# Three query stacks, one buffer for a batch's tokens, wider mask spreads and another order of steps in a fused decoder layer

### What does this kernel compute?

```python
B, S, D = 4, 512, 128; context: 154 rows; 16 heads of 8; 8 experts, the best 2
def attn(x, gamma):                       # self-attention by distance
    sq = jnp.sum(x * x, axis=-1)
    dist_sq = jnp.maximum(sq[:, :, None] + sq[:, None, :] - 2.0 * einsum('bie,bje->bij', x, x), 0.0)
    return einsum('bij,bje->bie', softmax(-gamma * dist_sq), x)
def xattn(query, ctx):                    # 16 heads, ALiBi bias slopes[h] * (i - j)
    scores = q @ k.T / sqrt(8) + slopes * (i - j)
    return softmax(scores) @ v @ Wo.T + bo
def ffn(h):                               # mask: 1 for the two best experts of a token
    out = einsum('bse,ehd,bsd->bsh', mask, expert_w, h)
    return out + einsum('bse,eh->bsh', mask, expert_b)
x = x + attn(layernorm(x), gamma)
x = x + xattn(layernorm(x), ctx)
x = x + ffn(layernorm(x))
```

### What was edited?

- `qs` has three buffers (batch b uses stack b mod 3), so only batch 3 waits for an earlier batch, batch 0, before its stack is overwritten.
- `x1` and `x2` are gone. The sums go into `xs`, the batch's own input tile, of which there are four; `gather` and `wo` lose the waits that guarded the shared buffers.
- The spread matmul of the mask contracts over 128 rows instead of 8, with `sel` padded by zero rows (its load grows from 16 KB to 256 KB). `ind`, unused in this build, has no buffer.
- `ORDER` and `TURNS` are new for every engine: `gather:2.0` now stands among `maxima:0.x`, `maxima:2.x` begins before `scores:1.0`, and `experts:0.x` moves to after `values:2.9`. `WARM` has 38 fillers instead of 65.

```diff
 WARM = {
-    "y1T:0.0": 28, "sqT:0.0": 4, "probs:1.1": 3, "maxima:0.0": 5, "y2T:3.0": 22, "query:3.0": 2,
-    "maxima:2.0": 1,
+    "y1T:0.0": 28, "sqT:0.0": 4, "probs:1.0": 1, "probs:2.0": 2, "maxima:1.0": 3,
 }
...
-        sel = sb("sel", [E, E, P], BF16)
+        sel = sb("sel", [P, E, P], BF16)
...
-        x1 = two("x1", [P, T, D])
...
-        qs = two("qs", [P, PAIRS, S], BF16)
+        qs = [sb(f"qs{i}", [P, PAIRS, S], BF16) for i in range(STACKS)]
+        qs = [qs[b % STACKS] for b in range(B)]
...
-        x2 = two("x2", [P, T, D])
...
             def qin(b, k):
...
-                if b >= 2 and k == 0:
-                    sp.wait_ge(st_ps, ITEMS * (b - 1))
+                if b >= STACKS and k == 0:
+                    sp.wait_ge(st_ps, ITEMS * (b - STACKS + 1))
...
             def gather(b, p):
...
-                if b >= 2 and p == 0:
-                    dve.wait_ge(x2_ready, through(PARTS3, b - 2, PARTS3[b - 2] - 1))
                 for t in ts:
-                    last = v.scalar_tensor_tensor(out=x1[b][:, t, :], in0=at("self", b, p)[:, tile(t)], scalar=rd1[b][:, t:t + 1],
+                    last = v.scalar_tensor_tensor(out=xs[b][:, t, :], in0=at("self", b, p)[:, tile(t)], scalar=rd1[b][:, t:t + 1],
                                                   in1=xs[b][:, t, :], op0=ALU.mult, op1=ALU.add)
...
             def wo(b, p):
...
-                if b >= 2:
-                    dve.wait_ge(stored, ONE * sum(PARTS3[:b - 1]))
-                v.tensor_tensor(x2[b][:, ts.start:ts.stop, :], parts_of(at("wo", b, p)[:, ts.start * P:ts.stop * P]),
-                                x1[b][:, ts.start:ts.stop, :], ALU.add).then_inc(x2_ready, 1)
+                v.tensor_tensor(xs[b][:, ts.start:ts.stop, :], parts_of(at("wo", b, p)[:, ts.start * P:ts.stop * P]),
+                                xs[b][:, ts.start:ts.stop, :], ALU.add).then_inc(x2_ready, 1)
...
-                    last = mm(at("spread", b, k)[:, i * n:(i + 1) * n], sel[:, e + i, :], maskT16[b][0:E, c], start=True, stop=True)
+                    last = mm(at("spread", b, k)[:, i * n:(i + 1) * n], sel[:, e + i, :], maskT16[b][:, c], start=True, stop=True)
```

More of the change, by code:

```diff
@@ L87 @@
[L87 to L101, removed]
+        probs:0.0 soft:0.2 probs:0.1 dist:0.3 soft:0.3 probs:0.2 probs:0.3 keys:0.1 dist:1.0 dist:1.1 sqT:2.0
@@ new lines @@
+        y1T:2.0 y2T:0.0 query:0.0 dist:1.2 dist:1.3 soft:1.0 soft:1.1 probs:1.0 y2T:0.1 soft:1.2 query:0.1
+        probs:1.1 dist:2.0 sqT:3.0 probs:1.2 soft:1.3 dist:2.1 probs:1.3 dist:2.2 soft:2.0 soft:2.1 dist:2.3
+        soft:2.2 probs:2.0 y2T:1.0 y1T:3.0 soft:2.3 probs:2.1 query:1.0 y2T:1.1 probs:2.2 query:1.1 probs:2.3
+        dist:3.0 dist:3.1 dist:3.2 y2T:2.0 dist:3.3 soft:3.0 soft:3.1 probs:3.0 soft:3.2 query:2.0 soft:3.3
+        probs:3.1 mT:0.0 probs:3.2 y2T:2.1 query:2.1 probs:3.3 scores:0.0 scores:0.1 scores:0.2 scores:0.3
@@ new lines @@
+        scores:0.4 scores:0.5 scores:0.6 scores:0.7 scores:0.8 scores:0.9 scores:0.10 y2T:3.0 scores:0.11
+        scores:0.12 scores:0.13 scores:0.14 query:3.0 scores:0.15 mT:1.0 scores:0.16 values:0.0 scores:0.17
+        scores:0.18 scores:0.19 y2T:3.1 values:0.1 query:3.1 scores:1.0 scores:1.1 scores:1.2 scores:1.3
+        scores:1.4 scores:1.5 scores:1.6 scores:1.7 aoT:0.0 scores:1.8 scores:1.9 scores:1.10 scores:1.11
+        mT:2.0 scores:1.12 scores:1.13 scores:1.14 scores:1.15 values:1.0 scores:1.16 scores:1.17 scores:1.18
@@ new lines @@
+        scores:1.19 y3T:0.0 scores:2.0 values:1.1 scores:2.1 mT:2.1 scores:2.2 scores:2.3 scores:2.4 scores:2.5
+        scores:2.6 values:2.0 mask:0.0 scores:2.7 scores:2.8 scores:2.9 aoT:1.0 scores:2.10 scores:2.11
+        values:2.1 scores:2.12 mT:3.0 scores:2.13 scores:2.14 scores:2.15 scores:2.16 scores:2.17 values:2.2
+        scores:2.18 scores:2.19 y3T:1.0 scores:3.0 scores:3.1 scores:3.2 mT:3.1 values:2.3 aoT:2.0 scores:3.3
+        mask:1.0 scores:3.4 scores:3.5 scores:3.6 scores:3.7 scores:3.8 scores:3.9 aoT:2.1 scores:3.10
@@ L102 @@
+        values:3.0 scores:3.11 y3T:2.0 values:3.1 scores:3.12 scores:3.13 scores:3.14 scores:3.15 scores:3.16
+        scores:3.17 aoT:3.0 y3T:2.1 values:3.2 scores:3.18 scores:3.19 values:3.3 mask:2.0 aoT:3.1 mask:2.1
+        y3T:3.0 y3T:3.1 mask:3.0 mask:3.1
     """,
     "vector": """
-        setup:0.0 stats1:0.0 stats1:1.0 y1:0.0 stats1:2.0 stats1:3.0 k_zeros:0.0 dist:0.0 dist:0.1 y1:1.0
-        dist:0.2 dist:0.3 rowmax:0.0 keys:0.0 dist:1.0 gather:0.0 dist:1.1 key_values:0.0 dist:1.2 dist:1.3
@@ L106 @@
[L106 to L115, removed]
@@ L121 @@
[L121 to L125, removed]
+        setup:0.0 stats1:0.0 k_zeros:0.0 stats1:1.0 y1:0.0 stats1:2.0 stats1:3.0 dist:0.0 dist:0.1 y1:1.0
@@ new lines @@
+        dist:0.2 dist:0.3 rowmax:0.0 keys:0.0 dist:1.0 gather:0.0 dist:1.1 key_values:0.0 key_values:0.1 y2:0.0
+        y1:2.0 gather:0.1 dist:1.2 dist:1.3 rowmax:1.0 y2:0.1 split:0.0 keys:0.1 dist:2.0 dist:2.1 split:0.1
+        gather:1.0 dist:2.2 dist:2.3 key_values:0.2 y2:1.0 rowmax:2.0 gather:1.1 key_values:0.3 y1:3.0
+        maxima:0.0 maxima:0.1 y2:1.1 maxima:0.2 maxima:0.3 maxima:0.4 maxima:0.5 maxima:0.6 maxima:0.7
+        maxima:0.8 gather:2.0 maxima:0.9 maxima:0.10 dist:3.0 dist:3.1 maxima:0.11 y2:2.0 maxima:0.12 dist:3.2
@@ new lines @@
+        maxima:0.13 maxima:0.14 dist:3.3 maxima:0.15 rowmax:3.0 maxima:0.16 maxima:0.17 maxima:0.18 maxima:0.19
+        maxima:0.20 maxima:0.21 gather:2.1 mcat:0.0 tail_values:0.0 y2:2.1 maxima:1.0 maxima:1.1 maxima:1.2
+        maxima:1.3 maxima:1.4 maxima:1.5 maxima:1.6 gather:3.0 maxima:1.7 maxima:1.8 maxima:1.9 maxima:1.10
+        maxima:1.11 maxima:1.12 y2:3.0 maxima:1.13 maxima:1.14 maxima:1.15 maxima:1.16 maxima:1.17 maxima:1.18
+        maxima:1.19 maxima:1.20 maxima:1.21 mcat:1.0 gather:3.1 maxima:2.0 maxima:2.1 maxima:2.2 y2:3.1
@@ new lines @@
+        maxima:2.3 maxima:2.4 maxima:2.5 maxima:2.6 maxima:2.7 maxima:2.8 maxima:2.9 maxima:2.10 maxima:2.11
+        divide:0.0 divide:0.1 maxima:2.12 maxima:2.13 mcat:2.0 maxima:2.14 maxima:2.15 maxima:2.16 wo:0.0
+        maxima:2.17 maxima:2.18 maxima:2.19 maxima:2.20 y3:0.0 maxima:2.21 maxima:3.0 maxima:3.1 mcat:2.1
+        divide:1.0 maxima:3.2 maxima:3.3 route:0.0 maxima:3.4 divide:1.1 maxima:3.5 maxima:3.6 maxima:3.7
+        maxima:3.8 maxima:3.9 maxima:3.10 mcat:3.0 maxima:3.11 maxima:3.12 divide:2.0 wo:1.0 maxima:3.13
@@ new lines @@
+        maxima:3.14 maxima:3.15 y3:1.0 maxima:3.16 maxima:3.17 maxima:3.18 maxima:3.19 maxima:3.20 maxima:3.21
+        divide:2.1 mcat:3.1 route:1.0 store:0.0 wo:2.0 divide:2.2 divide:2.3 y3:2.0 wo:2.1 divide:3.0
+        divide:3.1 y3:2.1 route:2.0 wo:3.0 divide:3.2 route:2.1 divide:3.3 y3:3.0 store:1.0 select:2.0
+        select:2.1 wo:3.1 select:2.2 select:2.3 select:2.4 y3:3.1 select:2.5 route:3.0 select:2.6 select:2.7
+        route:3.1 store:2.0 select:3.0 select:3.1 select:3.2 select:3.3 store:2.1 select:3.4 select:3.5
@@ L137 @@
-        tail_values:0.0 maxima:1.7 maxima:1.8 maxima:1.9 maxima:1.10 self:2.3 maxima:1.11 maxima:1.12 probs:3.1
-        probs:3.2 scores:0.0 maxima:1.13 scores:0.1 maxima:1.14 scores:0.2 scores:0.3 maxima:1.15 maxima:1.16
-        scores:0.4 maxima:1.17 scores:0.5 scores:0.6 maxima:1.18 scores:0.7 maxima:1.19 scores:0.8 maxima:1.20
-        scores:0.9 maxima:1.21 scores:0.10 scores:0.11 values:0.0 scores:0.12 scores:0.13 scores:0.14
-        scores:0.15 mT:1.0 scores:0.16 values:0.1 values:0.2 scores:0.17 scores:0.18 scores:0.19 values:0.3
@@ L142 @@
-        self:3.0 values:0.4 divide:0.0 scores:1.0 scores:1.1 divide:0.1 scores:1.2 probs:3.3 scores:1.3
-        scores:1.4 aoT:0.0 scores:1.5 self:3.1 scores:1.6 wo:0.0 scores:1.7 scores:1.8 scores:1.9 scores:1.10
-        scores:1.11 values:1.0 scores:1.12 scores:1.13 scores:1.14 values:1.1 scores:1.15 scores:1.16
-        scores:1.17 scores:1.18 values:1.2 values:1.3 y2T:2.0 scores:1.19 divide:1.0 query:2.0 values:1.4
-        y2T:2.1 y3T:0.0 divide:1.1 query:2.1 route:0.0 aoT:1.0 self:3.2 wo:1.0 self:3.3 mask:0.0 y2T:3.0
@@ L147 @@
-        query:3.0 maxima:2.0 y3T:1.0 maxima:2.1 y2T:3.1 maxima:2.2 maxima:2.3 maxima:2.4 maxima:2.5 query:3.1
-        maxima:2.6 maxima:2.7 maxima:2.8 maxima:2.9 maxima:2.10 maxima:2.11 route:1.0 maxima:2.12 maxima:2.13
-        experts:0.0 maxima:2.14 mT:2.0 experts:0.1 maxima:2.15 experts:0.2 maxima:2.16 maxima:2.17 experts:0.3
-        maxima:2.18 maxima:2.19 experts:0.4 mask:1.0 experts:0.5 maxima:2.20 maxima:2.21 scores:2.0 experts:0.6
-        scores:2.1 experts:0.7 scores:2.2 maxima:3.0 maxima:3.1 mT:2.1 maxima:3.2 maxima:3.3 scores:2.3
@@ L152 @@
-        scores:2.4 scores:2.5 maxima:3.4 values:2.0 scores:2.6 scores:2.7 maxima:3.5 maxima:3.6 maxima:3.7
-        scores:2.8 values:2.1 maxima:3.8 scores:2.9 values:2.2 maxima:3.9 maxima:3.10 maxima:3.11 values:2.3
-        scores:2.10 scores:2.11 maxima:3.12 maxima:3.13 divide:2.0 scores:2.12 values:2.4 scores:2.13
```

(161 more changed lines are left out.)

76 lines of the change are left out of this document (30 added, 46 removed).

### What does the profiler show before the change?

How to read it: one execution, slowest core, us unless ns; L and a number is a source line. 1 busy time by engine, 2 the same in 40 slices (tenths; PEclk the granted TensorE clock), 3 DMA queues, 4 the chain that set the end, 5 groups by cost and what they waited for, 6 DMA issues and landing times.

```text
span 201.0 us, 4390 instructions
## 1 busy us (share of the span) xinstructions
PE 188.8 (94%) x1527; PEld 123.5 (61%) x1527; DVE 151.2 (75%) x422; ACT 107.7 (54%) x219; POOL 68.5 (34%) x131
## 2 busy tenths in 40 slices
...
DMA packets 20029, 16.62 MB, mean 83 GB/s; under 512 B 1634, under 2 KB 18154, under 8 KB 19734
## 3 DMA queue, kind: packets, MB, share of 16 engines
...
...
## 4 chain that ended last, share of the span: by engine, by line
PE 67%; DVE 24%; issue 3%; SPq 2%; DMA 2%; ACT 1%; POOL 1%; ACTq 0%; DVEq 0%; POOLq 0%
PE bank L1488 16%; DVE nm L1117 12%; PE bank L1419 8%; PE bank L1390 8%; PE bank L1233 6%; PE bank L1352 5%; PE bank L1229 4%; PE bank L1282 4%; PE bank L1298 3%; PE bank L1469 2%; PE bank L1382 2%; PE bank L1415 2%; DVE rm L1022 2%; SPq L559 2%; DVE y L1006 2%
## 5 line engine op out<-in xcount | busy, mean ns | idle before, releaser
L938 ACT ACTIVATE pt<-bank 128x512 f32<-128x512 f32 x80 | 43.4, 602 | 18.2 <-PE bank L1390 17.3
L1117 DVE TENSOR_REDUCE nm<-bank 128x3 f32<-128x462 f32 (+1 forms) x88 | 48.3, 614 | 3.9 <-PE bank L1352 3.8
L1488 PE MATMUL bank<-ewT,ym 128*128 128x128 f32 x256 | 36.8, 293 | 0.9 <-POOL ym L823 0.9
L1488 PEld LDWEIGHTS bank<-ewT,ym 128*128 128x128 f32 x256 | 33.3, 205 | 2.1 <-POOL ym L823 1.1
L1352 PE MATMUL bank<-ks,qs 99*128 99x308 bf16 (+1 forms) x170 | 25.8, 269 | 2.0 <-DMA qs<-q_scratch 1.2
L823 POOL TENSOR_TENSOR ym<-mask_all,y3T 128x512 f32<-128x512 bf16 x16 | 18.5, 1185 | 17.1 <-DMA mask_all<-e_scratch 17.1
L1390 PE MATMUL bank<-qs,ks 105*128 105x256 bf16 (+1 forms) x96 | 21.3, 310 | 0.6 <-DMA qs<-m_scratch 0.4
L1352 PEld LDWEIGHTS bank<-ks,qs 99*128 99x128 bf16 x170 | 14.4, 100 | 11.4 <-issue 4.1
L806 POOL TENSOR_SCALAR ve<-mv 128x2 f32<-128x2 f32 (+1 forms) x6 | 1.2, 193 | 57.6 <-DVE mv L1001 57.6
L1229 PE MATMUL bank<-idle 128*128 128x512 bf16 x65 | 17.1, 415 | 1.5 <-DVE idle L990 1.5
L1419 PE MATMUL bank<-pt,vm 128*32 128x256 f32 (+1 forms) x192 | 18.5, 461 | 0.0
...
## 6 DMA issues: line engine op xcount, KB each, us to landing
...
```

The costliest lines, as they stand in the source:

```text
L938: nc.scalar.activation(pt[:, n % RING, :], at("scores", b, i)[:, :], ACT.Exp).then_inc(exps, 1)
L1117: v.tensor_reduce(nm[b][:, n:n + heads], at("maxima", b, g)[:, 0:heads * J].rearrange("p (s j) -> p s j", s=heads), AX.X, ALU.max, negate= ...
L1488: last = mm(at("experts", b, p)[:, tile(t)], ym[:, e, tile(t)], ewT[:, e, :], start=False, stop=(e == E - 1), skip_group_check=True)
```

### How fast was the old version?

| what | value |
|---|---|
| time, median of 3 (lowest to highest) | 201.96 us (201.62 to 202.09) |
| the profiled execution: its own time, its span | 202.76 us, 201.0 us |
| mean granted TensorE clock | 0.975 of full |
| TensorE (PE) busy | 188.8 us, 94%, 1527 matmuls |
| VectorE (DVE) busy | 151.2 us, 75% |
| ScalarE (ACT) busy | 107.7 us, 54% |
| GpSimd (POOL) busy | 68.5 us, 34% |
| DMA | 16.62 MB, mean 83 GB/s |
| chain that ended last, by engine | PE 67%, DVE 24%, issue 3%, sync queue 2%, DMA 2% |

### What was expected?

TensorE was taken to bound the kernel, busy 188.8 of 201.0 us. Fillers (7 to 10 us), idle time (4.45) and low clock (4), together about 17, gave about 185; some 2 us coming back made 187.0, between 182 and 193.

### Did it help?

The edit saved 7.5% of the run time.

The kernel after takes 186.83 us (median; 186.52 to 187.26) against 201.96 us before. The ratio is 0.9253, with a 95% interval from 0.9228 to 0.9278: 15.1 us less.

A forecast was written before the change was run, and what follows sets the result against it.

The forecast's parts named there:

- mechanism: Between 100 and 130 us: without the shared token buffer and two stacks, batch 2's queries and maxima precede batch 1's scores.
- TensorE bounds the kernel, and no other engine is full: Whole kernel: TensorE is busy 188.8 of 201.0 us; no other engine is full, VectorE having 151.2 us of work.
- 27 fillers fewer give back 7 to 10 us: 27 fillers fall out of TensorE's time; at 17.1 us for 65, that is about 7 to 10 us.
- TensorE's idle time from 110 to 130 us, 4.45 us, goes: TensorE's idle time from 110 to 130 us, 2.4 + 2.05 = 4.45 us, falls out of its time.
- the low clock there costs 4 us: From 110 to 130 us, TensorE's clock at 0.91 and 0.58 of full costs 3.3 + 0.7 = 4 us.
- the wider spread of the mask (128 rows in place of 8) costs nothing: The wider mask spread streams the same columns and should cost nothing; the larger `sel` load comes early.
- about 2 us come back, as TensorE waits for reductions and more is left behind the last scores: TensorE sometimes waits for reductions, and batch 0's moved experts leave more behind the last scores: some 2 us come back.

### Why was the prediction right, and its steps?

The prediction was 187.0 us, between 182 and 193; the kernel takes 186.83. Its mechanism held, but its terms did not: that they add up to 0.2 us from the time is luck.

**The main cause.** The order of the steps, together with the freedom it needs, is worth 13.0 of the 15.1 us. With the new buffers and the wide spread but the old lists the kernel took 199.85 us; with the new lists too, 186.83 us. The lists were tried as a whole, so which of their moves gives how much isn't shown; the traces show what they do together. Batch 2's queries and maxima no longer wait until batch 0 has left its second step; they fill the time in which the first batches' scores run. The wait then isn't there to be covered: between 100 and 130 us TensorE ran 168 matmuls before, 25 of them fillers (products of a constant tile that nothing reads), and 332 after. When the kernel after had to make do with two query stacks, with the smallest change to its lists, the wait for the queries' layout loads rose from 1.3 to 16.2 us, the clock fell to 0.61 in one stretch of 12 us, and the time went to 206.1 us. So the third stack is necessary for this order. That the shared token buffers had to go follows from the lists, and was not run: in the new order VectorE makes batch 2's tokens ahead of most of batch 0's maxima, while the old guard made that step wait for batch 0's second sum, which needs those maxima.

**TensorE bounds the kernel, and no other engine is full.** Right: it is busy for 176.1 of 184.9 us, and VectorE's share rose to 81% where 82% had been forecast.

**That 27 fillers fewer give back 7 to 10 us.** Too high. At 0.216 us each, as 22 of them take in a row before, 27 are 5.8 us, and their busy time fell by 6.6 us in the page, which misses two of those that are left. The 7 is their share of the busy time of all 65 (17.1 us), in which lone fillers count with their whole latency; the 10 has no working, and their mean duration (0.415 us) is a latency too. More important is what they were: with 25 of them left out of the kernel before and nothing put in their place it took 202.79 us, not less. Their time was waiting time; it came back only because the new order has work for it.

**That TensorE's idle time from 110 to 130 us, 4.45 us, goes.** About right, a little high. There are 0.59 us left in that stretch, and over the whole span idle time fell from 12.2 to 8.8 us.

**That the low clock there costs 4 us.** Too high: about half of it is there at most. Eight expert matmuls at the low clock did take 2.01 us where they later took 0.89. But thirteen runs of the kernel before, made beside the experiments, had a mean clock of 0.991 in nine of them and 0.974 or 0.975 in four, and their mean times are 202.0 and 202.3 us. So when the missing clock went from 1.8 us of a span of 201 (0.009 of it) to 5.0 (0.025), the time rose by some 0.3 us. An estimate from these numbers: even if all of the 1.8 us that is missing in most runs cost time, the clock is worth 2.1 us, not 4. The chain of waits before gives a reason, which no run tested: up to 122 us VectorE sets the pace, and there TensorE's clock costs nothing (start, length, what; L1117 is the reduction of the maxima, L1135 their last copy):

```profile
111.32 6.57 DVE nm L1117 x12
...
120.82 1.10 DVE mcat L1135
122.05 0.38 PE bank L1233 x2
```

Clock and idle time can't both be counted in full in one stretch.

**That the wider spread of the mask (128 rows in place of 8) costs nothing.** It was put at nothing, and it saves about 2 us. The reason given was that it streams the same columns. Its mean duration is indeed the same (271 and 272 ns), but a mean hides what happens between unlike matmuls. With the width alone put into the kernel before it took 200.07 against 202.17 us (ratio 0.9911); with the width taken out of the kernel after, the time rose by 1.9 us. The chain shows 0.10 us on the way to an 8-row matmul and 0.20 us on the way back.

**That about 2 us come back, as TensorE waits for reductions and more is left behind the last scores.** Neither place shows it. VectorE is the pace for a while between 114 and 128 us in the kernel after, but TensorE is idle only 0.59 us there. More is left behind the start of the last scores, 35.0 us against 29.1, but TensorE's idle time in it is 3.1 us against 3.3. The total of the forecast came out by luck: the clock, the fillers and the idle time were put too high, and against that stood the 2 us that were to come back and the width's 2 us that were missed.

The sum as the runs give it: with the width alone in the kernel before, the profile has 185.3 us busy and 12.6 idle; after, 176.1 and 8.8. The groups' busy times in the pages overlap, so their differences don't add up; counted so that each moment belongs to one matmul only, the trace gives of the 9.2 busy 6.5 to the fillers (16.7 to 10.2 us), 1.8 to the experts' matmuls (31.4 to 29.6 us, with none now at the low clock) and 0.9 to all others. With the 3.8 idle that is 13.0 us, and the width's 1.8 to 2.1 makes up the 15.1.
